# A two-layer MoE transformer kernel: the first transposed rows ahead of the first weight rounding, constants as a part of their own, another order

## The chip, the cores and the metric

The kernel runs on eight cores of one Trainium2 chip, cores 0 to 3 on one die and 4 to 7 on the other. Every core executes the same program on its own two sequences; nothing is exchanged between cores. The metric is device time of the slowest core in microseconds (us). A core has five instruction queues: TensorE (PE, its weight loads are shown as PEld), VectorE (DVE), ScalarE (ACT), GpSimd (POOL) and SyncE (SP), which issues all transfers here. Each queue is worked off in program order, and engines wait for each other by semaphores.

## The reference

Sixteen sequences of 256 rows of 128 features go through six residual stages, each on layer-normed rows:

```python
x = x + 0.5 * moe0(layernorm(x))     # 8 experts, top 2 of sigmoid scores + bias, square(relu)
x = x + attn0(layernorm(x))          # 16 heads of 8, semantic and rotary parts, a null key
x = x + 0.5 * moe0(layernorm(x))
x = x + 0.5 * moe1(layernorm(x))     # 8 experts, top 2 softmax, relu, biases
x = x + attn1(layernorm(x))          # 16 heads of 8, a bias by relative position
x = x + 0.5 * moe1(layernorm(x))

# moe0: xe = x * w_e ; out += square(relu(xe @ up_e.T)) @ down_e.T, over 8 experts
```

Every expert is computed for every row, scaled by the row's weight for it (zero for all but two).

## The kernel before

Each core holds its two sequences as two **streams**, `s0` and `s1`, and takes both through the stages `ffn0, attn0, ffn0, ffn1, attn1, ffn1`. Big products are made of 32-bit values split into a rounded part (`hi`) and a remainder (`lo`): an expert block is `x_hi*up_hi + x_lo*up_hi + x_hi*up_lo`, and likewise for `down`. The weights of the first layer come in eight chunks (up, down, up, ...) of 256 KB on SP's queue; ScalarE rounds a chunk (line 1009, `split_hi`) and VectorE makes its remainder in two halves (lines 1016 and 1018, `split_lo`).

A MoE stage of one stream begins with the norm: VectorE takes statistics (lines 141, 145) and subtracts the mean (line 152), PE transposes (line 173), ScalarE copies the transposed rows out as `xT` (line 180). From `xT` VectorE makes `x_hi` and `x_lo` (408, 409) and PE the gate scores (271); ScalarE takes their exponential (319), VectorE ranks the experts and forms the weights (425 to 447), PE transposes those (279), ScalarE copies them as `wT` (326), PE spreads them over partitions (242), and ScalarE copies the spread weights as `wb` (309). Then come the steps j = 0 to 7 of the stage: PE `up` (232 to 234), VectorE `scaled` = relu(up) times weight (384), ScalarE `h_hi` and `h` (338, 343), VectorE or GpSimd `h_lo` (399, 361), PE `down` (256 to 262). Between stages ScalarE also copies the attention's projection (`qkv`, line 629), of which GpSimd makes the rotary product (717).

**What sets the order.** Each engine's work is written as generators: one for each stream and a few for shared work (on VectorE `prepare` and `split_lo`, on ScalarE `split_hi` of both layers). `in_turn` starts all of them and then resumes one generator per character of `TURNS[engine]`: the digit names the generator, which runs to its next `yield`. The table is therefore the program order of each engine; nothing is reordered when it runs. The constants (identity matrix, gate weights and others) come in one transfer, `first`, right behind the transfer of the first stream's rows; ahead of `in_turn` VectorE waits for it and makes three small copies of it (lines 1105 to 1107), and PE waits for `const_ready` ahead of all its work (line 1138).

Of the kernel before, what the change touches and what calls it, by code (L numbers as in the profile page):

```python
# [11 lines left out]
ALU = mybir.AluOpType  # L12
# [21 lines left out]
WR = WCOPIES * NPARTS * E  # L34
# [41 lines left out]
class Link:  # L76
# [5 lines left out]
    def __call__(self, instruction):  # L82
# [8 lines left out]
        "003300333333333031120002030003130002310002100011111111111011001011000000110001000100000010111111111111111111"  # L91
        "000000100111000000100010001001011100111011101000110011001010100010010111000101010110001010111110001011010011"
        "000111000101000000101101101011001101111111100111011111100011000100001100010010001001001011110010110110111111"
        "10111111"),
    "scalar": (
        "202022202200001200000001030030013103110110111111111113301000001313111111000000000000000000100111101111110111"
        "111101101001000010010000000001101110111101111011000110010000001000100010100011001100010011110011110101110001"
        "011111111111111011100000000000000000000010010111111111110111111111011010010000000010000000011010001100110010"
        "10101111111011111111111111"),
    "gpsimd": (  # L100
        "001000211100000212211111002002022000022121221121111012010001112000100000100101100001011111111111000001111100"
        "0100000001110011111111"),
    "tensor": (
        "000000000100200001000000000100000001010011011101011111111111111111111111101000010000000010001100110001100001"
        "101001010100011011010001110111001111011011111011011010100101000001000100000000000010000110001011111110011111"
        "111101010111100100011101100001000000001000100010000000101001110011000010011101001101010000001011111101101111"
        "111011111001001101110001111111111110000101100001000111001000101100011001010011111001011101110011111011111101"
        "101010101010010000000000000000100100000000010000010010011110101101111100111000101100111110100011111111101111"
# [112 lines left out]
def ffn_pe(nc, pe, s, g, f, n, c):  # L221
# [46 lines left out]
    yield  # L268
    pe.wait_ge(s.xT_ready, n + 1)
# [598 lines left out]
def program(nc, a, out):  # L868

    ctx = ExitStack()  # L870
    with ctx:
# [6 lines left out]
        load_const, load_later, load_attn, load_tables = (sem(n) for n in "load_const load_later load_attn load_tables".split())  # L878
# [5 lines left out]
        at, view = 0, {}  # L884
        for name, columns in FIRST.items():
# [4 lines left out]
                  neg_half=view["neg_half"], eps=view["eps"], load_tables=load_tables, curve_step=curve_step, curves_stored=curves_stored)  # L890
# [120 lines left out]
        def split_lo(eng, v, f):  # L1011
            for _, n, _, (raw, hi, lo) in chunks(f):
                yield
                eng.wait_ge(f.hi_done, n + 1)
                halves = (slice(0, f.chunk // 2), slice(f.chunk // 2, f.chunk))
                v.tensor_tensor(lo[:, halves[0], :], raw[:, halves[0], :], hi[:, halves[0], :].bitcast(fp32), ALU.subtract)
                yield
                v.tensor_tensor(lo[:, halves[1], :], raw[:, halves[1], :], hi[:, halves[1], :].bitcast(fp32), ALU.subtract).then_inc(f.lo_done, 1)
# [46 lines left out]
        def _(dve):  # L1065
            v = nc.vector

            def prepare():
# [26 lines left out]
                for n in range(NPARTS):  # L1095
# [8 lines left out]
            dve.wait_ge(load_const, 16)  # L1104
            v.tensor_scalar(f0.gate, f0.gate, -1.0, None, ALU.mult)
            v.tensor_copy(g.ident_r[:, :], g.ident[:, :])
            v.tensor_copy(g.pick[:, :], view["pick"][0:WR, :]).then_inc(const_ready, 1)
# [4 lines left out]
                    + [prepare(), split_lo(dve, v, f0)])  # L1112
# [16 lines left out]
        def _(pe):  # L1129
# [8 lines left out]
            pe.wait_ge(const_ready, 1)  # L1138
# [75 lines left out]
```

## Time and profile before

| | |
|---|---|
| median of 3 runs | 301.65 us (301.4 to 302.17) |
| profiled execution | 301.66 us, slowest core's span 299.9 us |
| spans of the eight cores | 296.3 to 299.9 us |
| busy, share of the span | PE 87%, DVE 73%, ACT 65%, POOL 49% |
| chain that ended last | PE 69%, DVE 13%, ACT 8%, issue 3%, POOL 3%, DMA 2% |

A span runs from the first to the last instruction of a core. The profiled execution's time is 1.76 us above its longest span. The chain is the work that ended last, followed back from the last instruction.

### The profile page before, as it was taken

Reading aid. Unit: us, or ns where it says so; the run is one execution under the profiler, and the core shown is the slowest. Engines: PE = TensorE matmul, PEld = TensorE weight load, DVE = VectorE, ACT = ScalarE, POOL = GpSimd, SP = SyncE. Lnnn points to the kernel's source line nnn. Section 1 sums busy time; section 2 is a strip of 40 time slices with the busy share of each in tenths; the row PEclk is TensorE's granted clock in tenths of the full one; section 3 lists DMA queues with packets and bytes.
Section 4 is the critical chain, followed back from the end, with each engine's and each line's share of the span. In section 5 each row is a group of like instructions: output and inputs, shape, how many; then the busy total and the mean of one; then the engine's idle time right before and its main releaser. Section 6 shows DMA issues by size and latency. Waiting matters only on the chain.

```text
span 299.9 us, 5922 instructions; the slowest of 8 cores (296.3 to 299.9 us)
## 1 busy us (share of the span) xinstructions
PE 262.2 (87%) x1992; PEld 223.4 (75%) x1992; DVE 219.9 (73%) x776; ACT 194.6 (65%) x397; POOL 145.7 (49%) x186
## 2 busy tenths in 40 slices
PE   0489888868999879889999999968999699999995
PEld 0379778547566669789999998837566378999995
DVE  1698976588744577798789868877975549889673
ACT  1479789755575468588668667427748537669662
POOL 1015057931999615144746885343405306539752
PEclk9999999575555599999999999975555569999999
DMA  5999910000000000000699990000000000000000
GB/s 99 322 300 320 168 25 2 0 2 2 0 3 0 0 2 1 0 2 1 89 125 125 124 104 2 0 0 1 2 0 3 1 0 2 1 2 1 2 17 21
DMA packets 15711, 14.06 MB, mean 47 GB/s; under 512 B 1520, under 2 KB 13632, under 8 KB 15680
## 3 DMA queue, kind: packets, MB, share of 16 engines
q1 hardware_dynamic: 15680, 13.68, 24.9%
q8 instruction: 16, 0.26, 0.4%
q14 instruction: 15, 0.12, 0.2%
HBM read 12.36 MB, written 1.31 MB: 46 GB/s over the span
## 4 chain that ended last, share of the span: by engine, by line
PE 69%; DVE 13%; ACT 8%; issue 3%; POOL 3%; DMA 2%; SPq 0%; DVEq 0%; POOLq 0%; ACTq 0%
PE s_banks L527 8%; PE s_banks L232 7%; PE s_banks L262 6%; PE s_banks L234 6%; PE s_banks L233 6%; PE s_banks L256 6%; PE s_banks L257 6%; PE s_banks L583 4%; DMA ffn_up_raw<-in_up 2%; PE s_banks L534 2%; PE s_banks L242 2%; PE s_banks L555 2%; PE s_banks L556 2%; DVE s_junk L758 2%; PE s_banks L271 2%
## 5 line engine op out<-in xcount | busy, mean ns | idle before, releaser
L361 POOL TENSOR_TENSOR s_h_lo<-s_h,s_h_hi 128x512 fp32r<-128x512 f32 x56 | 75.9, 1369 | 81.2 <-ACT s_h L343 75.6
L338 ACT ACTIVATE s_h_hi<-s_scaled 128x512 fp32r<-128x512 f32 x96 | 60.0, 631 | 16.7 <-DVE s_scaled L389 9.1
L389 DVE SCALAR_TENSOR_TENSOR s_scaled<-s_banks,b,s_wb 128x256 f32<-128x256 f32 x128 | 54.6, 477 | 12.2 <-PE s_banks L234 9.3
L232 PE MATMUL s_banks<-s_x_hi,ffn_up_hi 128*128 128x256 f32 x192 | 58.1, 303 | 2.3 <-DVE s_scaled L384 1.1
L233 PE MATMUL s_banks<-s_x_lo,ffn_up_hi 128*128 128x256 f32 x192 | 55.2, 287 | 0.0
L234 PE MATMUL s_banks<-s_x_hi,ffn_up_lo 128*128 128x256 f32 x192 | 55.2, 287 | 0.0
L256 PE MATMUL s_banks<-s_h_hi,ffn_down_hi 128*128 128x256 f32 x192 | 50.2, 284 | 0.0
L257 PE MATMUL s_banks<-s_h_hi,ffn_down_lo 128*128 128x256 f32 x192 | 49.6, 281 | 0.0
L343 ACT ACTIVATE s_h<-s_scaled 128x512 f32<-128x512 f32 x76 | 47.2, 623 | 0.0
L232 PEld LDWEIGHTS s_banks<-s_x_hi,ffn_up_hi 128*128 128x128 f32 x192 | 37.7, 196 | 5.3 <-DVE s_scaled L384 3.0
L262 PE MATMUL s_banks<-s_h_lo,ffn_down_hi 128*128 128x256 f32 x192 | 38.7, 284 | 0.3 <-DVE s_h_lo L399 0.3
L233 PEld LDWEIGHTS s_banks<-s_x_lo,ffn_up_hi 128*128 128x128 f32 x192 | 37.9, 197 | 0.1
L234 PEld LDWEIGHTS s_banks<-s_x_hi,ffn_up_lo 128*128 128x128 f32 x192 | 37.6, 196 | 0.0
L257 PEld LDWEIGHTS s_banks<-s_h_hi,ffn_down_lo 128*128 128x128 f32 x192 | 36.2, 189 | 0.0
L256 PEld LDWEIGHTS s_banks<-s_h_hi,ffn_down_hi 128*128 128x128 f32 x192 | 36.2, 188 | 0.0
L262 PEld LDWEIGHTS s_banks<-s_h_lo,ffn_down_hi 128*128 128x128 f32 x192 | 29.2, 188 | 1.0 <-DVE s_h_lo L399 0.6
L384 DVE SCALAR_TENSOR_TENSOR s_scaled<-s_banks,s_wb 128x512 f32<-128x512 f32 x32 | 21.6, 684 | 5.6 <-PE s_banks L234 4.6
L527 PE MATMUL s_banks<-s_probs,s_v 128*32 128x256 f32 (+1 forms) x256 | 23.9, 528 | 0.1
L758 DVE CUSTOM_DVE_ANT_0 s_junk<-s_banks,mask 128x128 bf16<-128x128 f32 x64 | 18.6, 353 | 6.0 <-PE s_banks L556 6.0
L583 PE MATMUL s_banks<-s_q2T,s_kT 26*128 26x256 f32 x64 | 19.9, 560 | 3.2 <-ACT s_oT L614 2.7
L309 ACT COPY s_wb<-s_banks 128x512 f32<-128x512 f32 x32 | 18.6, 582 | 5.2 <-PE s_banks L242 5.0
L402 DVE SCALAR_TENSOR_TENSOR s_h_lo<-s_scaled,s_h_hi 128x512 fp32r<-128x512 f32 x20 | 18.7, 939 | 1.8 <-ACT s_h_hi L338 1.7
(159 smaller groups left out, 512.2 us busy)
## 6 DMA issues: line engine op xcount, KB each, us to landing
ffn_up_raw<-in_up SPq DMA_DIRECT2D x4, 512.0 KB, 8.9
ffn_down_raw<-in_down SPq DMA_DIRECT2D x4, 512.0 KB, 10.4
table_k<-curves_dram SPq DMA_DIRECT2D x16, 128.0 KB, 7.8
table_q<-curves_dram SPq DMA_DIRECT2D x16, 128.0 KB, 10.5
ffn_up_raw<-in_up SPq DMA_DIRECT2D x4, 256.0 KB, 7.8
ffn_down_raw<-in_down SPq DMA_DIRECT2D x4, 256.0 KB, 8.0
curves_dram<-s_curves SPq DMA_DIRECT2D x4, 256.0 KB, 12.3
wqkv<-in_wqkv SPq DMA_DIRECT2D x2, 192.0 KB, 3.5
```

The source lines that it names most:

```text
L232: mm(u, f.up_hi[:, k, :], m.x_hi[:, :], start=True, stop=False)
L233: mm(u, f.up_hi[:, k, :], m.x_lo[:, :], start=False, stop=False)
L234: last = mm(u, f.up_lo[:, k, :], m.x_hi[:, :], start=False, stop=True)
L256: mm(y, f.down_hi[:, k, :], h, start=k == 0, stop=False)
L257: mm(y, f.down_lo[:, k, :], h, start=False, stop=False)
L262: q = mm(y, f.down_hi[:, k, :], h, start=False, stop=last and i == 1 and f.b2 is None)
L338: nc.scalar.activation(m.h_hi[:, j % NH, :], m.scaled[:, j % NS, :], rounded).then_inc(s.hi_full, 1)
L343: nc.scalar.activation(m.h[:, j % NH, :], m.scaled[:, j % NS, :], rounded).then_inc(s.h_full, 1)
L361: nc.gpsimd.tensor_tensor(m.h_lo[:, j % NH, :], m.h[:, j % NH, :], m.h_hi[:, j % NH, :].bitcast(fp32), ALU.subtract).then_inc(s.lo_pool, 1)
L389: i = v.scalar_tensor_tensor(out=m.scaled[:, j % NS, k * T:(k + 1) * T], in0=s.ps[:, j % NU, k * T:(k + 1) * T], scalar=f.b1[:, 2 * j + k: ...
L527: i = mm(o, w.v[:, t, h, :], w.probs[:, h // 2 % NPR, h % 2, lo:hi], start=t == 0, stop=t == 1)
L583: mm(o[:, 0:T], w.kT[rows, j, 0:P], w.q2T[rows, j, 0:T], start=True, stop=True)
```

## The change

There are three edits. VectorE's three constant copies become a generator of their own (number 4), so that the table may place them anywhere. PE's wait for `const_ready` moves from ahead of all its work to the first gate product of each stream. And all four tables are other strings.

```diff
 TURNS = {
     "vector": (
-        "003300333333333031120002030003130002310002100011111111111011001011000000110001000100000010111111111111111111"
...
+        "004003333333330333303121000200021000331000201001111111111011010011100010010001100000000001101111111111111111"
...
     "scalar": (
-        "202022202200001200000001030030013103110110111111111113301000001313111111000000000000000000100111101111110111"
...
+        "002222020220200000100000130300031011131101111111011131010000013133111111000000000000000000100111011111110111"
...
@@ ffn_pe
     yield from norm_pe(nc, pe, s, g, n)
     yield
+    if n == 0:
+        pe.wait_ge(g.const_ready, 1)
     pe.wait_ge(s.xT_ready, n + 1)
@@ block.vector
-            dve.wait_ge(load_const, 16)
-            v.tensor_scalar(f0.gate, f0.gate, -1.0, None, ALU.mult)
-            v.tensor_copy(g.ident_r[:, :], g.ident[:, :])
-            v.tensor_copy(g.pick[:, :], view["pick"][0:WR, :]).then_inc(const_ready, 1)
+            def constants():
+
+                yield
+                dve.wait_ge(load_const, 16)
+                v.tensor_scalar(f0.gate, f0.gate, -1.0, None, ALU.mult)
+                v.tensor_copy(g.ident_r[:, :], g.ident[:, :])
+                v.tensor_copy(g.pick[:, :], view["pick"][0:WR, :]).then_inc(const_ready, 1)
+
...
-                    + [prepare(), split_lo(dve, v, f0)])
+                    + [prepare(), split_lo(dve, v, f0), constants()])
@@ block.tensor
             pe.wait_ge(load_const, 16)
-            pe.wait_ge(const_ready, 1)
```

Lines from 269 on are 2 higher in the changed kernel (from 1106 on by more). Its instructions on the engines, each as line, operation, output and inputs with the output's shape:

ScalarE at the program's start, before: the rounding of the first weight chunk stands ahead of `xT`.

```order
L1009 CAST ffn_up_hi<-ffn_up_raw 128x512 [waits load_ffn0_0]
L180 COPY s_xT<-s_banks 128x256 [waits s0_xT_psum]
L1009 CAST ffn_down_hi<-ffn_down_raw 128x512 [waits load_ffn0_1]
L319 ACTIVATE s_gexp<-s_banks,s_rstd 128x8 [waits s0_rstd_ready,s0_gate_psum]
L319 ACTIVATE s_gexp<-s_banks,s_rstd 128x8
```

The same place in the changed kernel:

```order
L180 COPY s_xT<-s_banks 128x256 [waits s0_xT_psum]
L321 ACTIVATE s_gexp<-s_banks,s_rstd 128x8 [waits s0_rstd_ready,s0_gate_psum]
L321 ACTIVATE s_gexp<-s_banks,s_rstd 128x8
L1011 CAST ffn_up_hi<-ffn_up_raw 128x512 [waits load_ffn0_0]
L1011 CAST ffn_down_hi<-ffn_down_raw 128x512 [waits load_ffn0_1]
```

`xT` and the exponential of the gate moved ahead of the first two roundings.

VectorE at the program's start, before, from the mean's subtraction to the start of the gate's arithmetic:

```order
L152 TENSOR_SCALAR s_xn<-s_x,s_mv 128x128 [waits s0_stats_ready]
L152 TENSOR_SCALAR s_xn<-s_x,s_mv 128x128
L1016 TENSOR_TENSOR ffn_up_lo<-ffn_up_raw,ffn_up_hi 128x256 [waits ffn0_hi]
L1018 TENSOR_TENSOR ffn_up_lo<-ffn_up_raw,ffn_up_hi 128x256
L408 CAST s_x_hi<-s_xT 128x256 [waits s0_xT_ready]
L409 TENSOR_TENSOR s_x_lo<-s_xT,s_x_hi 128x256 [waits s0_link]
L425 TENSOR_SCALAR s_gsub<-s_gexp 128x16 [waits s0_gate_exp]
```

In the changed kernel, from the same place; the gate's arithmetic goes on for ten more instructions, the last of them is the first row of the third piece:

```order
L152 TENSOR_SCALAR s_xn<-s_x,s_mv 128x128
L1110 TENSOR_SCALAR first<-first 128x8 [waits load_const]
L1111 CAST ident_r<-first 128x128
L1112 CAST pick<-first 80x8
L410 CAST s_x_hi<-s_xT 128x256 [waits s0_xT_ready]
L411 TENSOR_TENSOR s_x_lo<-s_xT,s_x_hi 128x256 [waits s0_link]
L427 TENSOR_SCALAR s_gsub<-s_gexp 128x16 [waits s0_gate_exp]
```

```order
L449 TENSOR_TENSOR s_wparts<-s_w,s_wparts 128x10x8 [waits s0_link]
L1018 TENSOR_TENSOR ffn_up_lo<-ffn_up_raw,ffn_up_hi 128x256 [waits ffn0_hi]
L1020 TENSOR_TENSOR ffn_up_lo<-ffn_up_raw,ffn_up_hi 128x256
L1018 TENSOR_TENSOR ffn_down_lo<-ffn_down_raw,ffn_down_hi 128x256 [waits ffn0_hi]
L1020 TENSOR_TENSOR ffn_down_lo<-ffn_down_raw,ffn_down_hi 128x256
```

The constants went from the program's first place to behind the subtraction, and the first chunk's remainder from ahead of the gate's arithmetic to behind it. PE's order there is the one of before: gate product, the six products of `up` 0, transposes of the weights (line 279, now 281).

ScalarE in the second stream's first stage, before: the copies of the first stream's projection follow step 1 (`h_hi` and `h` of a step stand next to each other).

```order
L338 ACTIVATE s_h_hi<-s_scaled 128x512 [waits s1_scaled_full]
L343 ACTIVATE s_h<-s_scaled 128x512
L309 COPY s_wb<-s_banks 128x512 [waits s1_scaled_full,s1_wb_full]
L629 ACTIVATE s_qkv<-s_banks,s_rstd 128x384 [waits s0_rstd_ready,s0_proj_psum]
L629 ACTIVATE s_qkv<-s_banks,s_rstd 128x384 [waits s0_proj_psum]
L338 ACTIVATE s_h_hi<-s_scaled 128x512 [waits s1_scaled_full]
```

In the changed kernel they follow step 5:

```order
L340 ACTIVATE s_h_hi<-s_scaled 128x512 [waits s1_down_done,s1_scaled_full]
L345 ACTIVATE s_h<-s_scaled 128x512 [waits s1_lo_pool]
L631 ACTIVATE s_qkv<-s_banks,s_rstd 128x384 [waits s0_rstd_ready,s0_proj_psum]
L631 ACTIVATE s_qkv<-s_banks,s_rstd 128x384 [waits s0_proj_psum]
L340 ACTIVATE s_h_hi<-s_scaled 128x512 [waits s1_down_done,s1_scaled_full]
```

They moved behind four steps of the second stream, and PE's projection (line 534) moved with them.

## Rows read from the trace of the kernel before

**Rows 1.** The cores: span and mean granted TensorE clock of each

```profile
core 0: 297.3 us, clock 0.839
core 1: 297.9 us, clock 0.856
core 2: 299.2 us, clock 0.840
core 3: 299.9 us, clock 0.846
core 5: 299.4 us, clock 0.840
core 6: 296.8 us, clock 0.839
```

**Rows 2.** Timeline of core 3: start us, duration us, engine, line, operation

```profile
0.81 0.42 SPq L1036 DMA_DIRECT2D s_x<-in_x  x1
...
4.67 0.17 DVE L1105 TENSOR_SCALAR first<-first 128x8 f32<-128x8 f32 x1 [4.67 <-DMA first<-in_first]
...
4.96 0.47 DVE L141 BATCH_NORM_STATS2 s_bn<-s_x 128x6 f32<-128x128 f32 x2
...
6.38 0.66 PE L173 MATMUL s_banks<-first,s_xn 128*128 128x128 f32 x2 [6.38 <-DVE s_xn L152]
...
9.01 0.62 ACT L1009 CAST ffn_up_hi<-ffn_up_raw 128x512 fp32r<-128x512 f32 x1 [6.91 <-DMA ffn_up_raw<-in_up]
...
9.53 0.37 ACT L180 COPY s_xT<-s_banks 128x256 f32<-128x256 f32 x1
9.66 0.43 DVE L1016 TENSOR_TENSOR ffn_up_lo<-ffn_up_raw,ffn_up_hi 128x256 fp32r<-128x256 f32 x1 [3.43 <-ACT ffn_up_hi L1009]
...
10.00 0.42 DVE L1018 TENSOR_TENSOR ffn_up_lo<-ffn_up_raw,ffn_up_hi 128x256 fp32r<-128x256 f32 x1
...
11.01 0.43 ACT L319 ACTIVATE s_gexp<-s_banks,s_rstd 128x8 f32<-128x8 f32 x2 [0.60 <-PE s_banks L271]
...
11.13 0.58 PE L232 MATMUL s_banks<-s_x_hi,ffn_up_hi 128*128 128x256 f32 x1 [0.16 <-DVE s_x_lo L409]
...
12.37 0.41 PE L234 MATMUL s_banks<-s_x_hi,ffn_up_lo 128*128 128x256 f32 x1
...
14.01 0.24 DVE L447 TENSOR_TENSOR s_wparts<-s_w,s_wparts 128x80 fp32r<-128x80 f32 x1
...
14.31 0.44 PE L279 MATMUL s_banks<-ident_r,s_wparts 128*80 128x128 f32 x2 [1.53 <-DVE s_wparts L447]
...
16.09 0.58 ACT L309 COPY s_wb<-s_banks 128x512 f32<-128x512 f32 x1
...
17.19 0.68 DVE L384 SCALAR_TENSOR_TENSOR s_scaled<-s_banks,s_wb 128x512 f32<-128x512 f32 x1
```

**Rows 3.** Line 1036 on core 3: the transfer of the first rows

```profile
DMA to landing us min/median/max: 2.6/2.6/2.6
```

**Rows 4.** Timeline of core 6: the first spread weights and the first scaling

```profile
13.08 0.58 ACT L309 COPY s_wb<-s_banks 128x512 f32<-128x512 f32 x1
...
13.76 0.69 DVE L384 SCALAR_TENSOR_TENSOR s_scaled<-s_banks,s_wb 128x512 f32<-128x512 f32 x1 [0.16 <-ACT s_wb L309]
```

**Rows 5.** Timeline of core 2: the constants' arrival and the first scaling

```profile
5.44 0.17 DVE L1105 TENSOR_SCALAR first<-first 128x8 f32<-128x8 f32 x1 [5.44 <-DMA first<-in_first]
...
16.41 0.69 DVE L384 SCALAR_TENSOR_TENSOR s_scaled<-s_banks,s_wb 128x512 f32<-128x512 f32 x1 [0.80 <-ACT s_wb L309]
```

**Rows 6.** Busy time by stretch, core 3: stretch, length, PE, PEld, DVE, ACT, POOL, clock, DMA

```profile
17.00:38.00 21.00, 19.04 (x129) 17.31 (x130) 18.95 (x61) 17.09 (x32) 4.85 (x5) 1.00 0.94 262
128.00:195.00 67.00, 65.92 (x547) 63.18 (x546) 57.52 (x168) 47.69 (x96) 39.82 (x37) 1.00 0.60 64
```

**Rows 7.** Timeline of core 3: copies of the projection, and the rotary product

```profile
41.74 1.07 ACT L629 ACTIVATE s_qkv<-s_banks,s_rstd 128x384 f32<-128x384 f32 x2
...
50.05 0.54 POOL L717 TENSOR_TENSOR s_turned<-s_qkv,sin 128x128 f32<-128x128 f32 x1
```

**Rows 8.** The page's costliest groups: one step's rounding on ScalarE, busy and mean ns

```profile
L338 ACT ACTIVATE s_h_hi<-s_scaled 128x512 fp32r<-128x512 f32 x96 | 60.0, 631 | 16.7 <-DVE s_scaled L389 9.1
```

More of the change, by code:

```diff
@@ L90 @@
     "vector": (
-        "003300333333333031120002030003130002310002100011111111111011001011000000110001000100000010111111111111111111"
-        "000000100111000000100010001001011100111011101000110011001010100010010111000101010110001010111110001011010011"
-        "000111000101000000101101101011001101111111100111011111100011000100001100010010001001001011110010110110111111"
-        "10111111"),
+        "004003333333330333303121000200021000331000201001111111111011010011100010010001100000000001101111111111111111"
@@ L95 @@
+        "100000010011100000010001000100101110011101110101100001101001000110000111101001000111000110101111001001100100"
+        "110001110001100000010101101011101110011111110011101111110001100010000110001000100101001001111010010110111101"
+        "111111111"),
     "scalar": (
-        "202022202200001200000001030030013103110110111111111113301000001313111111000000000000000000100111101111110111"
-        "111101101001000010010000000001101110111101111011000110010000001000100010100011001100010011110011110101110001"
@@ L98 @@
-        "011111111111111011100000000000000000000010010111111111110111111111011010010000000010000000011010001100110010"
-        "10101111111011111111111111"),
+        "002222020220200000100000130300031011131101111111011131010000013133111111000000000000000000100111011111110111"
+        "111101101001000010000000100001101110111011111010111000010000010000100001010011010001100101101111011100110000"
+        "111111111111110111100000000000000000000010010111111111110111111111101010000100000001000000101010001001110011"
@@ L100 @@
+        "10010111101111111111111111"),
     "gpsimd": (
-        "001000211100000212211111002002022000022121221121111012010001112000100000100101100001011111111111000001111100"
-        "0100000001110011111111"),
+        "001000212110000021221111100200002020022121211221111010100011100010000201020011100101001111111111000001111100"
+        "1000000001010111111111"),
     "tensor": (
-        "000000000100200001000000000100000001010011011101011111111111111111111111101000010000000010001100110001100001"
@@ L105 @@
[L105 to L108, printed above, removed]
+        "000000000000120000000000001001000001000101110111111111111011111111111111101000010000000010010011100001010011"
@@ L109 @@
+        "010001011000011100110001110111001111011011111011011001100100100100000001000000000100000101001011111101011111"
+        "011111010111000100101011110100000000100000100000100000100100011100010111110110000100011000001011111101111011"
+        "111110111001100001111111001111100111100100110001000101001011010001100110010101111001011101110011111011111101"
+        "101010010100100000100000000000100100000100000010010000111000100111111101001101011000100101111011111111111111"
         "11111111111111111"),
@@ L889, in program @@
                   pick=sb("pick", [WR, E], fp32r), lower=view["lower"],
-                  neg_half=view["neg_half"], eps=view["eps"], load_tables=load_tables, curve_step=curve_step, curves_stored=curves_stored)
+                  neg_half=view["neg_half"], eps=view["eps"], load_tables=load_tables, const_ready=const_ready, curve_step=curve_step, curves_stored=curves_stored)
         def split_matrices(name, blocks, stack):
```

## The prediction

> **What bounds the kernel now.** I read the cores first: the longest span, 299.9 us, is core 3's, and core 5 (299.4) and core 2 (299.2) stand close behind [rows 1]. Whatever helps core 3 alone is worth 0.7 us at most, so these cores have to be followed together. The profiled execution's 301.66 us is core 3's span and 1.76 us around it, and is equal to the median of 301.65, so the sum below can be made on the spans and carried over unchanged.
>
> Then I read the stretches. In 128 to 195 us PE is busy 65.92 of 67 us at a clock of 1.00 [rows 6]: work that starts on time is passed at PE's pace, and a stall comes back only where PE has idle time. The page's chain of waits, which gives PE 69%, says the same. So the beginning matters, where PE waits. The timeline of core 3 shows it: the rows are transposed by 7.04 (6.38 + 0.66), yet their copy `xT` starts only at 9.53, since ScalarE stands at the first weight rounding from 9.01 on, and that waited for its transfer. From `xT` the chain runs through the gate's exponential (11.01), the last part of the weights (14.01), PE's transposes of them (14.31), the copy of the spread weights (16.09) and the first `scaled` (17.19), which is the start of the steady work [rows 2]. A first core to compare with is core 6, where `scaled` starts at 13.76 [rows 4] and the span is 296.8 [rows 1]: 3.43 us earlier against 3.1 us shorter. I take 0.90 of a gain at the first `scaled` as what reaches the end. Two cores are a thin basis for a factor, but nothing nearer is in the trace.
>
> **The change part by part.** First *ScalarE's first copy*. On core 3 the rows' transfer is issued at 0.81 and lands after 2.6 [rows 3], at 3.41. The statistics no longer stand behind the constants, so they start there; before, statistics at 4.96 gave transposes at 6.38, 1.42 later, so the transposes come at about 4.85, when the identity has landed as well (4.67). Their 0.66 gives `xT` at 5.5 against 9.53 [rows 2]. This 4.0 us does not go through whole, for the chain behind it is another:
>
> - `xT` to exponential 1.48 (9.53 to 11.01): 7.0.
> - Exponential to the end of the weights' parts 3.24 (11.01 to 14.25): 10.25. VectorE does the same work in it as before.
> - Now the remainder of the first chunk, which stood ahead at 9.66 and lay in the wait for `xT`, comes behind the gate's arithmetic: two halves, 0.76 from start to end (9.66 to 10.42): 11.0.
> - PE has `up` 0 ahead of the transposes of the weights, and `up` 0 waits for that remainder. Its six products start 1.24 apart from first to last (11.13 to 12.37), five steps of 0.25, so six are 1.49: 12.5. Bounds: 1.24 if the transposes overlap the last product, 1.65 if they wait for its end (1.24 + 0.41). Before, they lay in PE's wait of 1.53 for the weights.
> - Transposes to the copy of the spread weights 1.78 (14.31 to 16.09): 14.3.
> - That copy to the first `scaled` 0.68, from core 6 [rows 4], where nothing stands between; on core 3 it was 1.10, as VectorE was late: 15.0.
>
> So the first `scaled` moves from 17.19 to 15.0 on core 3, 2.2 us, and 0.90 of it is 2.0.
>
> At one place of this a rule about queues can be weighed. On core 3 `xT`, whose input was there at 7.04, started at 9.53, behind a rounding that came to its turn at 9.01 [rows 2]. The Trainium skill, "TensorE: Matmul & The Clock Gate", section "Architectural detail: the array is 16× 32×32, not 1× 128×128", says that ScalarE and VectorE take their queues strictly in order and that TensorE only pulls weight loads ahead of products in flight; the trace agrees, with the 2.49 us between 7.04 and 9.53. By it the transposes of the weights cannot pass an `up` 0 that still waits, and the first `scaled` comes at 15.0; could they pass, it would come about 2.2 us earlier (10.25 + 0.06 + 1.78 + 0.68 = 12.8).
>
> *What the roundings lose*: the first one now waits behind the exponential, 7.0 + 0.43 = 7.45, where on core 3 its data came at 9.01 anyway. It is needed for the remainder at 10.25. From its data at 9.01 it ends at 9.63, 0.6 before the need; a core on which they come more than 0.6 later still loses the difference, once. I cost it at nothing.
>
> *The constants* (three rows from 4.67 on, 0.29 to the statistics at 4.96 [rows 2]) go behind the mean's subtraction, and PE asks for `const_ready` only at the gate product, after `xT` at 5.5 + 0.37 = 5.9. They would begin at about 4.85 and end at 5.2: hidden behind transposes and copy. Were that cover gone, the cost is 0.3. On a core whose constants land late the gain shrinks, since the identity is part of that transfer: on core 2 they came at 5.44 [rows 5]. There transposes start at 5.45 instead of 4.85, and the chain ends at 15.6 against 16.41 [rows 5]: 0.8.
>
> *What falls behind*: counted in the program order, VectorE makes eleven halves of remainders before the first `scaled` in the old table and nine in the new one. Two halves of some 0.38 (0.76 / 2) go into the stretch behind it, where VectorE is busy 18.95 of 21 us [rows 6] and so has 2.05 us idle. Between nothing and 0.76 I take half, 0.4, for PE, busy 19.04 there, waits for VectorE in part. So core 3 gains 2.0 − 0.4 = 1.6 and ends at 298.3; core 2 gains 0.7 (0.90 × 0.8) − 0.4 = 0.3 to 0.4 and ends at 298.8. Core 2 is then the slowest, 1.1 below 299.9. Between this 1.1 and core 3's 1.6 I take 1.45, nearer to core 3's, since such a late landing of the constants is not bound to fall on a slow core again.
>
> *The later reorderings* are many; the trace shows none of the stalls that they would make, so I bound them at one place. ScalarE's copies of the projection, of which GpSimd's rotary product is made, ended at 42.81 (41.74 + 1.07) and move behind four steps of the second stream: at two roundings of 0.63 [rows 8] each 4 × 2 × 0.63 = 5.0, so 47.8. The product started at 50.05 [rows 7], 2.2 us behind that. Nothing is lost by the sum; if PE's projection comes late as well, the loss begins. Elsewhere I take the reorderings at nothing, between the gain and the loss that the rivals price.
>
> Forecast: 301.66 − 1.45 = 300.2.
>
> **The rivals.**
>
> *A, the forecast*: 300.2, own range 299.5 to 301.0 (the bounds of `up` 0, ± 0.2; nothing or 0.76 for the two halves, ± 0.4; core 2 or core 3 last, ± 0.35). Chance 0.55.
>
> *B, the clock takes it back*. Core 1 and core 5 are granted 0.856 and 0.840 over the span, and their spans are 297.9 and 299.4 [rows 1]: 1.5 us, as much as the whole forecast gain. In 128 to 195 the clock of core 3 is 1.00, over its whole span 0.846 [rows 1, 6], so it is below full in other stages, and how long differs between cores. If the core that ends last is one that spends 1.5 us more at the low level, the time is 300.2 + 1.5 = 301.7, no change. For it: the six cores shown draw clocks from 0.839 to 0.856 under one program. Against: core 6 has the lowest of them and the shortest span of them, so the start outweighs it there. Chance 0.20.
>
> *C, more than the start*. VectorE's idle 2.05 us in 17 to 38 [rows 6] is closed too by the new order, since the same work is better fitted: 300.2 − 2.0 = 298.2. For it: 17 to 38 is one stretch of six that could gain so. Against: PE, busy 19.04 there, has no more than 1.96 to give. Chance 0.12.
>
> *D, slower by the projection*. The copies of the projection come later than 47.8, since PE's projection itself stands behind four steps of the second stream and those wait for VectorE. The first loss is at 2.2 us later [rows 7]; a further 1.45 is paid by the gain of the start, and 0.9 more is needed to be seen: it decides from 4.6 us later on, that is with copies that end at 52.4. Four steps that take 2.5 us each instead of 1.25 (one stream's whole pace instead of two roundings) would do it and add 5 us: rotary product at 52.8, 2.8 late, 300.2 + 2.8 = 303.0. For it: the rotary product cannot start without the copies, and the second stream's steps are paced by VectorE, busy 18.95 of 21 us just before [rows 6]. Against: the second stream's steps give PE work meanwhile, so a late product need not leave PE idle. Chance 0.08.
>
> The remaining 0.05 is for reorderings in the later stages that I did not price, either way.
>
> **How the numbers follow.** About 0.3%, 0.9 us, is what a measurement here tells from no change: faster ends at 300.75, slower begins at 302.55. Faster: A below 300.75, some 0.48 of its 0.55, and all of C, with a rest of 0.02: 0.62. Same: B's 0.20 and A's upper end, 0.07: 0.27. Slower: D's 0.08 and 0.03 of the rest: 0.11. The range from 298.1 to 302.0 holds A, B and C, with the rest outside; it is wide because C and B lie on both sides of A.
>
> **What would show each step.** `xT` on core 3 at 5.5 to 6 and the exponential 1.5 behind it; PE's wait for the weights (1.53 before the transposes in line 279) gone and a wait of `up` 0 for the remainder in its place; the first `scaled` near 15.0 on cores like 3, with the cores closer together; a stretch of 128 to 195 that is the same but begins 1 to 2 us earlier; copies of the projection near 48 and the rotary product no later than 50. Wrong it would be if the first `scaled` came early and the span did not follow (B or D), if the roundings' transfers landed later than 9.6 on most cores, so that the remainder waits for them, or if the spans fell by more than the first `scaled` did (C).

## The result, and the profile after

The changed kernel takes 0.9938 of the time of before (95% interval 0.9921 to 0.9954): medians 299.74 us against 301.76 us. By the ratio that is 1.87 us less; 1.45 were forecast. Executions in the chip's slower state, in which the cores of a die show a lower clock, are left out of ratios and means here, not of the two medians.

The cores of the changed kernel, span and mean granted clock:

```profile
core 0: 294.0 us, clock 0.861
core 1: 296.6 us, clock 0.845
core 2: 296.8 us, clock 0.845
core 3: 298.3 us, clock 0.840
...
core 6: 295.7 us, clock 0.856
```

Against the kernel before seven of the eight spans are shorter; core 4's is 0.3 us longer (296.6 against 296.3). The slowest is again core 3, here also the core with the lowest clock of the eight. The time is that of the slowest core, and which one that is changes from execution to execution. A steadier figure is used beside it below: the **mean span**, over the eight cores and all executions kept, with its standard error. It was 297.8, 297.7 and 297.5 (± 0.1) for the kernel before in the three series of runs below, and 296.0 (with the result) and 295.7 (± 0.1, in the third series) for the changed kernel.

The start of core 3, which answers to [rows 2] (timeline: start us, duration us, engine, line, operation):

```profile
3.49 0.49 DVE L141 BATCH_NORM_STATS2 s_bn<-s_x 128x6 f32<-128x128 f32 x2 [3.49 <-DMA s_x<-in_x]
...
4.71 0.16 DVE L1110 TENSOR_SCALAR first<-first 128x8 f32<-128x8 f32 x1
...
4.94 0.66 PE L173 MATMUL s_banks<-first,s_xn 128*128 128x128 f32 x2 [4.94 <-DVE s_xn L152]
...
5.64 0.37 ACT L180 COPY s_xT<-s_banks 128x256 f32<-128x256 f32 x1 [3.55 <-PE s_banks L173]
...
7.19 0.42 ACT L321 ACTIVATE s_gexp<-s_banks,s_rstd 128x8 f32<-128x8 f32 x2 [1.18 <-PE s_banks L273]
...
9.88 0.62 ACT L1011 CAST ffn_up_hi<-ffn_up_raw 128x512 fp32r<-128x512 f32 x1 [2.27 <-DMA ffn_up_raw<-in_up]
...
10.19 0.24 DVE L449 TENSOR_TENSOR s_wparts<-s_w,s_wparts 128x80 fp32r<-128x80 f32 x1
...
10.53 0.42 DVE L1018 TENSOR_TENSOR ffn_up_lo<-ffn_up_raw,ffn_up_hi 128x256 fp32r<-128x256 f32 x1
...
11.43 0.55 PE L232 MATMUL s_banks<-s_x_hi,ffn_up_hi 128*128 128x256 f32 x1 [4.28 <-DVE ffn_up_lo L1020]
...
12.85 0.41 PE L281 MATMUL s_banks<-ident_r,s_wparts 128*80 128x128 f32 x2
...
14.55 0.59 ACT L311 COPY s_wb<-s_banks 128x512 f32<-128x512 f32 x1 [0.37 <-PE s_banks L242]
...
15.24 0.69 DVE L386 SCALAR_TENSOR_TENSOR s_scaled<-s_banks,s_wb 128x512 f32<-128x512 f32 x1 [0.60 <-ACT s_wb L311]
```

`xT` starts at 5.64 instead of 9.53, the first `scaled` at 15.24 instead of 17.19. PE's wait of 1.53 us for the weights is gone; in its place stands one of 4.28 us of `up` 0 for the first chunk's remainder. The other cores changed less: over the eight the first `scaled` went from 13.8 to 17.9 us (mean 16.08) to 14.9 to 15.5 (mean 15.12). It was mainly cores whose first weight chunk landed late that had been held up before: on cores 1, 3, 5 and 7 the first rounding began at 8.48 to 9.76, on the others at 5.04 to 6.86. Core 6, the earliest before, now starts 1.76 us later (15.52 against 13.76). So the mean gained 0.96 us and core 3 1.95.

The stretches of core 3, as in [rows 6] (length, PE, PEld, DVE, ACT, POOL, clock, DMA share, GB/s):

```profile
17.00:38.00 21.00, 18.29 (x135) 16.93 (x134) 20.31 (x67) 17.98 (x35) 7.68 (x8) 1.00 0.94 266
128.00:195.00 67.00, 65.39 (x536) 62.30 (x534) 54.26 (x173) 44.82 (x88) 40.30 (x41) 0.98 0.58 64
```

The copies of the projection and the rotary product, in core 3's timeline:

```profile
44.24 1.03 ACT L631 ACTIVATE s_qkv<-s_banks,s_rstd 128x384 f32<-128x384 f32 x2
...
47.20 0.53 POOL L719 TENSOR_TENSOR s_turned<-s_qkv,sin 128x128 f32<-128x128 f32 x1
```

In 17 to 38 us VectorE is busy 20.31 instead of 18.95 us: it has little idle time left there. In 128 to 195 PE is busy 65.39 of 67 us, about as before (65.92). The copies come 2.5 us later than in [rows 7], the rotary product 2.85 us earlier.

### The profile page after: what moved, and what is told of

It is laid out like the page before. It is cut to its first block, busy times and chain, and to the rows that moved or that the text cites. A ratio compares the mean times of both kernels' runs of the same rounds, so it can differ in the third digit from the quotient of the medians.

```text
span 298.3 us, 5924 instructions; the slowest of 8 cores (294.0 to 298.3 us)
## 1 busy us (share of the span) xinstructions
PE 260.2 (87%) x1992; PEld 224.7 (75%) x1992; DVE 217.7 (73%) x776; ACT 195.8 (66%) x397; POOL 146.0 (49%) x186
## 2 busy tenths in 40 slices
DMA packets 15711, 14.06 MB, mean 47 GB/s; under 512 B 1520, under 2 KB 13632, under 8 KB 15680
## 4 chain that ended last, share of the span: by engine, by line
PE 58%; DVE 10%; SPq 9%; POOL 9%; DMA 6%; ACT 4%; issue 3%; DVEq 0%; POOLq 0%; ACTq 0%
PE s_banks L232 6%; PE s_banks L262 6%; DMA curves_dram<-s_curves 6%; PE s_banks L256 6%; PE s_banks L234 5%; PE s_banks L233 5%; PE s_banks L257 5%; PE s_banks L529 5%; SPq L1005 5%; PE s_banks L585 3%; PE s_banks L536 2%; POOL s_probs L694 2%; PE s_banks L547 2%; DVE s_junk L760 2%; PE s_banks L557 2%
## 5 line engine op out<-in xcount | busy, mean ns | idle before, releaser
L256 PE MATMUL s_banks<-s_h_hi,ffn_down_hi 128*128 128x256 f32 x192 | 51.0, 288 | 0.0
L234 PEld LDWEIGHTS s_banks<-s_x_hi,ffn_up_lo 128*128 128x128 f32 x192 | 38.2, 199 | 0.0
L256 PEld LDWEIGHTS s_banks<-s_h_hi,ffn_down_hi 128*128 128x128 f32 x192 | 36.4, 190 | 0.4
L529 PE MATMUL s_banks<-s_probs,s_v 128*32 128x256 f32 (+1 forms) x256 | 22.6, 498 | 2.4 <-POOL s_probs L694 2.2
L674 ACT ACTIVATE s_probs<-s_biased_scores 128x384 f32<-128x384 f32 x32 | 15.9, 522 | 6.4 <-DVE s_biased_scores L834 4.0
## 6 DMA issues: line engine op xcount, KB each, us to landing
curves_dram<-s_curves SPq DMA_DIRECT2D x4, 256.0 KB, 14.2
```

What stands on the lines that cost most here:

```text
L234: last = mm(u, f.up_lo[:, k, :], m.x_hi[:, :], start=False, stop=True)
L256: mm(y, f.down_hi[:, k, :], h, start=k == 0, stop=False)
L529: i = mm(o, w.v[:, t, h, :], w.probs[:, h // 2 % NPR, h % 2, lo:hi], start=t == 0, stop=t == 1)
```

## The experiments

The ratio is to the kernel before in the same series (95% interval). The third column is the mean span minus that of before, ± its standard error; the fourth the mean start of the first `scaled` over the eight cores of the profiled execution; the fifth ("stage end") the same for the last addition of the second stream's first stage (line 457, here 459), at about 51 us. Before, these two are 16.08 and 52.07.

The last two columns come from one execution each. Where an order ran twice up to there, the stage ends differ by 0.2 us (changed kernel, 51.01 and 50.80), 0.3 (order of before, 52.07 and the 52.39 of "changed from 180 us") and 0.9 (weights transposed early). Small differences in the last column show nothing by themselves.

| run | ratio | mean span, us | first scaled | stage end |
|---|---|---|---|---|
| changed kernel again | 0.9924 (0.9893 to 0.9956) | −1.85 ± 0.14 | 15.14 | 50.80 |
| start alone | 0.9967 (0.9944 to 0.9991) | −0.44 ± 0.17 | 15.16 | 51.93 |
| rest alone | 0.9978 (0.9953 to 1.0004) | −1.01 ± 0.21 | 15.87 | 51.99 |
| ScalarE's start alone | 1.0029 (1.0010 to 1.0048) | +1.08 ± 0.11 | 17.21 | 53.26 |
| constants back | 0.9998 (0.9964 to 1.0032) | −0.23 ± 0.19 | 16.67 | 52.45 |
| changed to 100 us | 0.9937 (0.9914 to 0.9959) | −1.40 ± 0.16 | 14.97 | 50.87 |
| changed from 180 us | 0.9983 (0.9958 to 1.0007) | −0.40 ± 0.20 | 16.01 | 52.39 |
| old order, second scaled early | 1.0055 (1.0031 to 1.0078) | +2.05 ± 0.17 | 15.19 | 53.34 |
| changed, second scaled late | 0.9947 (0.9918 to 0.9975) | −1.27 ± 0.15 | 14.97 | 52.46 |
| weights transposed early | 0.9943 (0.9917 to 0.9970) | −2.64 ± 0.17 | 14.32 | 50.71 |
| the same again | 0.9928 (0.9897 to 0.9958) | −2.65 ± 0.12 | 14.06 | 49.80 |
| spread early as well | 0.9970 (0.9946 to 0.9995) | −0.88 ± 0.15 | 14.68 | 52.57 |

The mean granted clock differs a little between the rows. Over the executions of before a core with a clock higher by 0.01 had a span shorter by 1.0 to 1.3 us. It matters in three rows: rest alone (0.854 against 0.849 of before in its series, worth about 0.5 of its 1.01), second scaled late (0.856 against 0.850, worth about 0.7) and second scaled early in the old order (0.845 against 0.850, about 0.5 of the 2.05 that it is longer). These differences are more than four times their standard error of about 0.001, so they go with the order and are not the chance of a few executions; what in the order makes them is not shown. The first row is the changed kernel in the last of the three series:

> The changed kernel once more, beside the others on one chip: mean span of the cores 296.0 within 0.2, time 0.62% below before.

It came as expected on the mean (295.7, at 1.8 below before) and a little faster in time.

**Start alone.** The order of before, with the first 18 turns of VectorE and the first 12 of ScalarE as changed:

```diff
 "vector":
-"00330033333333303" + rest of before
+"004003333333330333" + the same rest
 "scalar":
-"202022202200" + rest of before
+"002222020220" + the same rest
```

> The order of before with the changed start alone: constants as a part of their own behind the mean's subtraction, xT and the exponential ahead of the first rounding, the first remainder behind the gate's arithmetic; everything from about 18 us on in the order of before. Theory S (the start gives the whole gain): first scaled near 15.2 us on every core and a time of 0.62% below before, about 299.9. Theory L (part of the gain comes from the later order): first scaled near 15.2 as well, but only 0.2 to 0.45% below before, 300.4 to 301.1, since the mean of the cores starts only 0.96 us earlier (16.08 to 15.12 us over the eight cores).

The first `scaled` came at 15.16, and 0.33% is what reached the end: theory L. Of the 0.92 us that the first `scaled` gained in the mean, 0.14 are left at the end of the second stream's stage in the profiled execution. From first `scaled` to there it took 36.77 us, where before took 35.99 and the changed kernel takes 35.89 and, in its second execution, 35.66. About half of the difference to before is TensorE's clock, which fell to the lower level for some 3.4 us from 34 on, on cores 0, 2 and 3. Cores 0 and 1 in 34 to 38 us (the clock is the third column from the end):

```profile
34.00:38.00 4.00, 3.83 (x19) 3.46 (x18) 2.87 (x11) 3.23 (x6) 0.00 (x0) 0.59 1.00 334
34.00:38.00 4.00, 2.84 (x20) 2.22 (x19) 3.79 (x13) 2.85 (x7) 1.23 (x3) 1.00 0.94 228
```

Those three cores took 37.4 us, the other five 36.4. Between 25 and 48 us no core of before fell, and core 6 alone of the changed kernel, in both its executions; the seven others took 35.8 and 35.5 us in the mean. How many cores fall there is in part chance: five did in one execution of "weights transposed early" and one in the other.

**Rest alone.** The first 17 turns of VectorE and 12 of ScalarE as before, everything behind them as changed (constants first).

> The counterpart: the start of before (constants first, rounding ahead of xT, first remainder ahead of the gate's arithmetic) with the later order of the change. Theory S: 301.7, no change within 0.3%; first scaled between 13.8 and 17.9 us as before. Theory L: 0.2 to 0.45% below before, 300.4 to 301.1.

Its interval just includes no change; the mean span is 1.01 ± 0.21 us shorter, half of it with the higher clock. At 52 us nothing is to be seen (51.99 against 52.07), but by the spread above that doesn't show that the changed order earns nothing there without the early start. By the mean spans the two parts nearly add up: 0.44 and 1.01 make 1.45 ± 0.3, against the 1.85 ± 0.14 of the first row. That either needs the other is not shown.

**ScalarE's start alone.**

```diff
 "vector": "4" + the whole of before
 "scalar":
-"202022202200" + rest of before
+"002222020220" + the same rest
```

> The order of before with ScalarE's first 12 turns alone as in the change: xT and the exponential ahead of the first rounding, VectorE still makes the first chunk's remainder ahead of the split of x and the gate's arithmetic, constants first. Theory that the two edits need each other: the remainder waits for a rounding that starts when its data land, at 9 to 9.9 us, and the gate's arithmetic waits behind it on VectorE, so the first scaled comes at 16.5 to 17.2 on all cores and the time is within 0.3% of before, or slower by up to 0.2% as the early cores lose their lead. Rival: ScalarE's order alone carries the gain: first scaled near 15.2, 0.5% faster.

The timeline of its core 3 shows why it is slower:

```profile
6.91 0.37 ACT L180 COPY s_xT<-s_banks 128x256 f32<-128x256 f32 x1 [4.82 <-PE s_banks L173]
...
8.84 0.62 ACT L1011 CAST ffn_up_hi<-ffn_up_raw 128x512 fp32r<-128x512 f32 x1
...
9.49 0.43 DVE L1018 TENSOR_TENSOR ffn_up_lo<-ffn_up_raw,ffn_up_hi 128x256 fp32r<-128x256 f32 x1 [3.42 <-ACT ffn_up_hi L1011]
...
10.83 0.17 DVE L427 TENSOR_SCALAR s_gsub<-s_gexp 128x16 f32<-128x16 f32 x1
```

The exponential is done before 9, but on VectorE the gate's arithmetic (10.83) stands behind the remainder, which waited 3.42 us for the rounding. The stall only moved from ScalarE's queue to VectorE's. The time (0.29% longer) is at the edge of what was expected; so is the first `scaled`, 17.21 in the mean with one core at 18.17.

**Constants back.** The changed kernel with generator 4 at the head of VectorE's table instead of in third place.

```diff
-"00400333..."
+"40000333..."
```

> The changed kernel with the three constant copies back at the head of VectorE's program, everything else as changed. If the part of their own is needed for the early start: statistics at 4.9 to 5.0 instead of 3.5 on a core like core 3, PE's transposes at 6.4 instead of 4.9, first scaled 0.9 to 1.4 us later (16.1 to 16.6 instead of 15.2), mean span of the cores 0.8 to 1.2 above the changed kernel's 296.0. Rival: the identity and the first weight chunk land so late that it doesn't matter: first scaled less than 0.4 later, span the same within 0.3.

```profile
4.58 0.17 DVE L1110 TENSOR_SCALAR first<-first 128x8 f32<-128x8 f32 x1 [4.58 <-DMA first<-in_first]
...
4.87 0.48 DVE L141 BATCH_NORM_STATS2 s_bn<-s_x 128x6 f32<-128x128 f32 x2
...
6.29 0.66 PE L173 MATMUL s_banks<-first,s_xn 128*128 128x128 f32 x2 [6.29 <-DVE s_xn L152]
```

On core 3 the statistics, which need nothing of the constants, start at 4.87 instead of 3.49. The mean first `scaled` is 1.55 later than in the changed kernel, the mean span about 1.5 longer (297.5 against 296.0): more than expected, and the whole gain is lost.

**Changed to 100 us, changed from 180 us.** All four tables as changed up to the point where both streams are past the first attention, and as before from there; and the reverse with the cut in the second stream's fourth stage.

```diff
 first 110 turns of "vector", 105 of "scalar", 37 of "gpsimd", 148 of "tensor" as changed, then before
 first 192 turns of "vector", 201 of "scalar", 77 of "gpsimd", 310 of "tensor" as before, then changed
```

> The changed kernel's order on all engines up to the point where both streams are through the first attention (about 100 us), the order of before from there on. By the end of the second stream's first stage it must stand as the changed kernel does (statistics behind that stage 1.06 us earlier than before in the mean of the cores, against 0.14 with the changed start alone). Theory L1 (the gain beyond the start lies in the first 60 us, since the old order from 17 us on cannot use the earlier start): mean span of the cores about 1.0 us below before (296.8), and the time 0.3 to 0.4% below. Theory L2 (it lies in the last stages): mean span 0.4 to 0.5 below before, as with the start alone (297.3).

> The order of before up to the second stream's fourth stage (about 180 us, constants at the head as before), the changed order from there on: the second attention and the last MoE stages. Theory L2: mean span of the cores 0.7 to 1.2 us below before (296.6 to 297.1), the first stream ending its last stage near 282 us instead of 289. Theory L1: mean span as before, 297.8 within 0.3.

The first has 1.40 of the changed kernel's 1.7 to 1.85 us (the gain was expected at 1.0) and its whole time, 0.63%; the second has 0.40 ± 0.20. So most of what the start alone doesn't bring lies in the order between 17 and 100 us: L1. A smaller part may lie late. L1's reason, that the old order cannot use the earlier start, is not shown: the changed order is worth about as much behind the early start (1.40 − 0.44 = 0.96) as without it (1.01, what may lie late included).

**The place of the second scaled.** In the run with the start alone VectorE's second `scaled` stands behind the second stream's statistics and mean subtraction, in the changed kernel ahead of them. This one place was exchanged in either kernel (the `scaled` also passes a turn of `prepare`, and in the changed kernel a half of a remainder):

```diff
 start alone ("old order, second scaled early"), VectorE behind its first 18 turns:
-1120 + rest
+0112 + rest
 changed kernel ("changed, second scaled late"), VectorE behind its first 19 turns:
-03121 + rest
+31210 + rest
```

> The run with the changed start in the old order, with one edit more: VectorE's second scaled stands ahead of the second stream's statistics and mean subtraction, as in the changed kernel, instead of behind them. If that place is what takes half of the start's gain back: second scaled at 17.3 instead of 18.2 on a core like core 3, first scaled to the end of the second stream's first stage 0.6 to 0.9 us shorter than 36.8, mean span of the cores 0.5 to 0.9 below that run's 297.3, that is 296.4 to 296.8. Rival: the place of one scaled does not matter, many small moves do: within 0.3 of 297.3.

> The reverse on the changed kernel: the second scaled behind the second stream's statistics and mean subtraction, nothing else. By the first theory second scaled near 18.6 instead of 17.3, mean span 0.5 to 0.9 above the changed kernel's 296.0; by the rival within 0.3.

The reverse came out within the theory (0.6 above the changed kernel's mean in its series, and the stage ends 1.7 us later). The direct run went the other way, by +2.5 us against the run with the start alone. So the theory falls as it stood: the place of the `scaled` isn't what counts. PE's rows tell what does. The run with the start alone, core 1 (PE's timeline; L173 is the transposes of the second stream):

```profile
17.81 0.41 PE L234 MATMUL s_banks<-s_x_hi,ffn_up_lo 128*128 128x256 f32 x1
18.03 0.63 PE L173 MATMUL s_banks<-first,s_xn 128*128 128x128 f32 x2
...
20.10 0.28 PE L233 MATMUL s_banks<-s_x_lo,ffn_up_hi 128*128 128x256 f32 x1
20.22 0.28 PE L234 MATMUL s_banks<-s_x_hi,ffn_up_lo 128*128 128x256 f32 x1
```

The old order with the second `scaled` early, core 1:

```profile
18.09 0.41 PE L234 MATMUL s_banks<-s_x_hi,ffn_up_lo 128*128 128x256 f32 x1
19.21 0.69 PE L173 MATMUL s_banks<-first,s_xn 128*128 128x128 f32 x2 [0.70 <-DVE s_xn L152]
...
22.03 0.41 PE L232 MATMUL s_banks<-s_x_hi,ffn_up_hi 128*128 128x256 f32 x1
22.24 0.41 PE L233 MATMUL s_banks<-s_x_lo,ffn_up_hi 128*128 128x256 f32 x1
...
23.93 0.28 PE L256 MATMUL s_banks<-s_h_hi,ffn_down_hi 128*128 128x256 f32 x1
24.05 0.28 PE L257 MATMUL s_banks<-s_h_hi,ffn_down_lo 128*128 128x256 f32 x1
```

The changed kernel, core 3:

```profile
18.35 0.63 PE L242 MATMUL s_banks<-s_wT,pick 80*128 80x256 f32 x2
18.77 0.41 PE L232 MATMUL s_banks<-s_x_hi,ffn_up_hi 128*128 128x256 f32 x1
...
21.32 0.28 PE L232 MATMUL s_banks<-s_x_hi,ffn_up_hi 128*128 128x256 f32 x1
21.43 0.28 PE L233 MATMUL s_banks<-s_x_lo,ffn_up_hi 128*128 128x256 f32 x1
```

The changed kernel with the second `scaled` late, core 0:

```profile
18.23 0.63 PE L242 MATMUL s_banks<-s_wT,pick 80*128 80x256 f32 x2
19.39 0.58 PE L232 MATMUL s_banks<-s_x_hi,ffn_up_hi 128*128 128x256 f32 x1 [0.53 <-DVE s_scaled L386]
...
23.18 0.41 PE L232 MATMUL s_banks<-s_x_hi,ffn_up_hi 128*128 128x256 f32 x1
23.39 0.38 PE L233 MATMUL s_banks<-s_x_lo,ffn_up_hi 128*128 128x256 f32 x1
23.60 0.29 PE L234 MATMUL s_banks<-s_x_hi,ffn_up_lo 128*128 128x256 f32 x1
```

At first PE's products start 0.21 us apart, later 0.12: it begins at the lower level of its clock and goes over to the upper one. On the cores shown, in the two kernels in which it doesn't wait around 18 to 19 us, that happens at 19.8 to 20; in the two in which it waits 0.53 or 0.70 us (for `scaled`, or for the second stream's rows, which the early `scaled` had made later) at 23.4 to 23.8. The slow stretch is 3.5 to 3.9 us longer there. Averaged over the cores the first three products in a row less than 0.14 us apart begin at 20.4 (start alone), 20.7 and 20.3 (changed, two executions), but at 23.3 and 23.0 us with these waits.

Not every core follows. All eight cores have the wait in either run, but only six go over late (at 22.9 to 25.8 us by the same three products). The other two, cores 3 and 4 in the run with the early `scaled` and cores 2 and 5 in the one with the late `scaled`, are at the upper pace already when the wait ends. Core 3 of the run with the early `scaled`, where the transposes behind the wait take 0.44 us instead of core 1's 0.69:

```profile
18.89 0.44 PE L173 MATMUL s_banks<-first,s_xn 128*128 128x128 f32 x2 [0.70 <-DVE s_xn L152]
```

From first `scaled` to the end of the second stream's stage these two take 36.6 us, the six 38.0 to 39.5; in the run with the late `scaled` the two take 35.8, the six 37.3 to 39.2. The order is the same on all eight, so most of what the moved `scaled` costs, 1.4 us and more, goes through the clock; at the upper level in time, the old order takes about what it takes with the start alone (36.4) and the changed order what it takes unmoved (35.8).

The Trainium skill, "TensorE: Matmul & The Clock Gate", section "What's actually happening", says that the slow level is the array's default and activity releases it; the rows agree, with the slow products at the start and the faster ones after some us of work.

**Weights transposed early.** The changed kernel, with PE's order changed in the first stage of the first stream, and ScalarE's `wT` copy two roundings earlier:

```diff
-    up(0); yield; transposes of the weights; yield; spread_weights(0)
+    transposes of the weights; yield; up(0); yield; spread_weights(0)
 "scalar":
-"002222020220" + rest
+"002202220220" + rest
```

> The changed kernel, and in the first stage of the first stream PE transposes the weights ahead of up 0 instead of behind it, and ScalarE copies them (wT) behind the second rounding instead of behind the fourth. If PE's order holds the transposes back, as the prediction has it: transposes at 10.5 instead of 12.7, wT copy near 11.2, spread weights right behind up 0 at 12.9, first scaled at 14.3 to 14.5 instead of 15.2, and 0.9 of the 0.8 us reaches the end: 0.25% below the changed kernel, 299.2, 0.85% below before. Rival: the steps after it are bound by the weights' roundings and remainders, which come no earlier, so nothing reaches the end and the time is that of the changed kernel, 299.9, 0.62% below before.

> The run with PE's transposes of the weights ahead of up 0 once more, beside the changed kernel: mean span of the cores 0.9 below it, 295.1. If the slowest core follows the mean, the time is 0.3% below the changed kernel's; if the draw of the clock on the slowest core decides, the times are equal within 0.15%.

```profile
10.69 0.44 PE L283 MATMUL s_banks<-ident_r,s_wparts 128*80 128x128 f32 x2 [3.34 <-DVE s_wparts L455]
...
11.16 0.37 ACT L334 CAST s_wT<-s_banks 80x256 fp32r<-80x256 f32 x1 [2.32 <-PE s_banks L283]
...
11.45 0.55 PE L232 MATMUL s_banks<-s_x_hi,ffn_up_hi 128*128 128x256 f32 x1 [0.32 <-DVE ffn_up_lo L1026]
...
13.53 0.59 ACT L317 COPY s_wb<-s_banks 128x512 f32<-128x512 f32 x1 [0.44 <-PE s_banks L242]
...
14.22 0.69 DVE L392 SCALAR_TENSOR_TENSOR s_scaled<-s_banks,s_wb 128x512 f32<-128x512 f32 x1 [0.37 <-ACT s_wb L317]
```

The transposes run at 10.69, the first `scaled` at 14.22 on core 3, as expected. The mean span is 0.80 below the changed kernel's in the same series. The gain in time that was expected, 0.25 to 0.3%, was not seen: the times, 0.9928 and 0.9924 of before, cannot be told apart, and the first run had 0.9943; the slowest core was 2.4 us above the mean here, 1.8 in the changed kernel. Whether this version is faster as timed stays open; it is on the mean of the cores.

**Spread early as well.** As above, with the first two spread products ahead of `up` 0 too, and ScalarE's copy of them behind the third rounding:

```diff
-    up(0); yield; spread_weights(0)
+    spread_weights(0); yield; up(0)
 "scalar":
-"002202220220" + rest
+"002202022220" + rest
```

> As the run with PE's transposes of the weights ahead of up 0, and the first two spread products ahead of it too, with ScalarE's copy of the spread weights behind the third rounding. Spread at 11.6, wb copy at 12.2, up 0 from 12.2 to 13.8, first scaled near 13.9 instead of 14.3 in the mean. If such a start still reaches the end by 0.9, the mean span of the cores is 0.3 to 0.4 below that run's 295.1. Rival: VectorE and ScalarE, which both have the weights' roundings and remainders ahead of the steps, take it back in the stretch from 14 to 34 us: mean span 295.1 or above.

The first `scaled` of core 3 came at 13.90, as expected for the mean; the mean itself is 14.68, later than without this step (14.32 and 14.06), and the mean span is 1.8 us longer. The rival's outcome came, but what it names, VectorE and ScalarE, is not the main thing seen: that is PE's clock. PE's transposes of the second stream in its core 3:

```profile
19.18 0.44 PE L173 MATMUL s_banks<-first,s_xn 128*128 128x128 f32 x2 [1.33 <-DVE s_xn L152]
```

Two stretches of the same core (the clock is the third column from the end):

```profile
20.00:24.00 4.00, 3.76 (x20) 3.61 (x19) 3.50 (x13) 2.88 (x6) 1.65 (x2) 0.59 0.99 217
24.00:28.00 4.00, 4.00 (x36) 4.00 (x35) 3.38 (x9) 2.61 (x7) 1.45 (x2) 0.99 0.98 323
```

PE was fast from 17.3 on, waited 1.33 us for the second stream's rows, and went back to the lower level until 24: 20 products in 4 us instead of 36. Seven cores have such a wait, of 1.3 to 1.7 us (core 1 one of 0.40). On five of them the clock fell at 19 to 21 us, and these took 38.5 to 38.9 us from first `scaled` to the end of the second stream's stage. Cores 0 and 5 waited as long without falling there and took 36.3 and 37.6, core 1 35.7.

## Why the prediction came out

The direction and the time came out, and the way through the start did; the division of the gain between its terms did not, and that the time fits is in part luck: two errors of opposite sign.

- **ScalarE's first copy: right.** Forecast for core 3: `xT` 5.5, exponential 7.0, weights' parts 10.25, `up` 0 at 11.0, transposes 12.5, spread copy 14.3, `scaled` 15.0. Measured: 5.64, 7.19, 10.43, 11.43, 12.85, 14.55, 15.24. The remainder ended 0.3 late, `up` 0 started 0.4 late, and the steps behind it gained half of that back.
- **`up` 0 holds the transposes: right**, and they came to 10.69 when they were put ahead of it. The alternative figure of 12.8 was wrong: `scaled` needs `up` 0 as well, and in the run with the transposes ahead comes at 14.2. The Trainium skill, "TensorE: Matmul & The Clock Gate", section "Architectural detail: the array is 16× 32×32, not 1× 128×128", names weight loads as what TensorE's queue can pull ahead of products in flight. The transposes are products, and 12.85 against 10.69, with the input ready at 10.43 and 10.63, agrees.
- **Roundings at nothing: right, in this execution by a hair.** Their data landed between 8.9 and 9.9 us on seven of eight cores; on core 3 the rounding ended at 10.50, the need was at 10.43, and the remainder waited 0.10 us. An earlier gate would gain little here without earlier weights. In the second execution of the changed kernel the first rounding began at 7.2 to 8.8, with an end more than 1 us ahead of the need.
- **Constants hidden: right.** Three copies from 4.71 to 5.08, ahead of the gate product at 6.16. Put back, they cost the whole gain.
- **0.90 of a gain reaches the end: right in two cases, not as a rule.** With the constants back 1.55 us later became about 1.5 longer, with the transposes early 0.8 to 1.1 earlier became 0.8 to 0.9 shorter; with the start in the old order 0.92 became 0.44 ± 0.17.
- **What falls behind: mis-sized for this order.** Taken at 0.4 of 0.76. In the old order from first `scaled` to the end of the second stream's stage it is 0.78 (36.77 against 35.99), and 0.4 on the five cores whose clock didn't fall; in the changed order it is −0.1 and −0.3 (35.89 and 35.66). That the two halves of remainders make the 0.4 is not shown.
- **The later reorderings at nothing: this step failed.** The changed order up to 100 us is worth about 1.0 us of mean span behind the early start (−1.40 against −0.44), and the whole changed order about as much without it (−1.01 ± 0.21). The forecast of 1.45 lies near the measured 1.87 because the start was taken too high (alone it brings 0.33%, 1.0 us, and 0.44 by the mean span) and the order behind it too low (the other 0.9). Which of its moves bring it is not settled. What can be seen is that VectorE's idle time in 17 to 38 fell from 2.05 to 0.69 us on core 3. Rival C saw that place, and its sign came: the mean span fell by 1.7 to 1.85 us, more than the first `scaled` did (0.96). Its 298.2 was too much.
- **Core 2 as the last, for its late constants: not so.** In the changed kernel the constants came latest on core 6 (`scaled` 15.52, 0.4 later than the mean), whose span is one of the shorter, 295.7. The last core is one with a low clock.
- **Rival B** did not come: mean granted clocks are 0.849 to 0.850 before and 0.851 to 0.852 after. In the runs with `scaled` moved and with the spread early the clock did take the gain of the start, or part of it. **Rival D** did not come either: the copies ended at 45.3, not 47.8, since the second stream's steps come earlier (the first `h_hi` at 34.94 instead of 37.65 on core 3), and the rotary product at 47.2 is ahead of its 50.05.

## What to carry to other kernels

When a stall at the start is removed, look at every queue that the late item passes: the rounding had to leave ScalarE's front, its remainder VectorE's, and the constants the statistics' way, and with ScalarE's part alone, or with the constants put back, the gain was gone. What is gained at the start reaches the end only as far as the order behind it has no new waits. Here half a microsecond of waiting of PE at its lower clock cost most cores 1.4 us and more, and the order behind the start brought as much as the start itself or more, so look at both. Follow the mean of the cores as well as the slowest when fractions of a per cent are at stake.

## What the runs showed of the hardware

PE's products were 0.21 us apart until about 20 us and 0.12 behind that, while the profile's clock column says 1.00 for both: the spacing of the rows shows the level there, the column doesn't. With waits of PE of 0.52 to 0.80 us around 18 to 19 us the change came 3.5 to 3.9 us later, on six of eight cores in either run; on the others the products were at the upper pace when the wait ended. With waits of 1.3 to 1.7 us shortly behind the change the lower level came back on five of seven cores, on core 3 for some 3.3 us. Three cores of the run with the start alone fell back from 34 us on, for some 3.4 us, and took 37.4 us instead of the others' 36.4 from first `scaled` to the end of the second stream's stage. Of the eight cores the slowest had in the mean a clock of 0.841 where all had 0.850 (33 executions of before), so a shorter mean span need not show in the time.
